# Two 16-head attentions on one core: both additions of a chunk together on VectorE, values ahead of the first maxima on TensorE

### Which function is being tuned?

```python
# first attention
scores = jnp.einsum('bhqd,bhkd->bhqk', q * scale, k)
scores = scores + ((1.0 - attention_mask) * -10000.0)[:, None, :, :]
probs = jax.nn.softmax(scores, axis=-1)
ctx = jnp.einsum('bhqk,bhkd->bhqd', probs, v)
...
# second attention
scores = jnp.einsum('bhqd,bhkd->bhqk', q, k) * scale[None, :, None, None]
scores = scores + _rel_bias(bias_table, tq, tk)[None]
scores = jnp.where(key_padding_mask[:, None, None, :], neg, scores)
attn = jax.nn.softmax(scores, axis=-1)
out = jnp.einsum('bhqk,bhkd->bhqd', attn, v)
out = out.transpose(0, 2, 1, 3).reshape(b, tq, DIM)
out = out @ Wo + bo
```

### What was edited?

TensorE, in a chunk with maxima, goes scores, values, first maxima, (output), sums, second maxima, third maxima; it was scores, first maxima, values, (output), second maxima, sums, third maxima. VectorE makes both additions one behind the other and then all reduces; the first reduce stood between the additions. The attention without additions keeps its order.

```diff
                     units = UNITS[i] if b + 1 < B else ()
                     scores(n)
-                    if units:
+                    if units and not adds:
                         maxima(b + 1, units[0])
                     if n:
                         values(n - 1)
+                    if units and adds:
+                        maxima(b + 1, units[0])
                     if wo and i == 1 and b:
                         output(b - 1)
-                    if units:
+                    if units and not adds:
                         maxima(b + 1, units[1])
                     if n:
                         sums(n - 1)
+                    if units and adds:
+                        maxima(b + 1, units[1])
                     if len(units) == 3:
                         maxima(b + 1, units[2])
...
                     add(n, 0)
-                    if units:
+                    if units and not adds:
                         reduce(b + 1, units[0])
                     add(n, 1)
+                    if units and adds:
+                        reduce(b + 1, units[0])
                     for u in units[1:]:
                         reduce(b + 1, u)
```

### What does the profiler show before the change?

The page is one execution under the profiler, slowest core; times in us unless marked ns, Lnnn a source line. Parts: engine busy times, 40 slices in busy tenths (PEclk is TensorE's granted clock), DMA queues, the critical chain, the costliest instruction groups (busy, mean ns, idle before and its releaser), DMA issues. The chain is left out here.

```text
span 1394.5 us, 20140 instructions
## 1 busy us (share of the span) xinstructions
PE 1241.9 (89%) x6923; PEld 573.0 (41%) x6923; DVE 873.9 (63%) x1393; ACT 659.3 (47%) x1248; POOL 566.0 (41%) x517
## 2 busy tenths in 40 slices
PE   5887879757997899999999999999859998878998
PEld 2223332234663344444444444444337763213443
DVE  3775857463335678886888688778374437423654
ACT  4354445463544656555566465545334435453222
POOL 1011210135740646665766567757407752110000
PEclk9899989868999999999999999999979999797999
DMA  9600030056924012222222222222051132000520
GB/s 262 243 1 12 28 100 1 1 220 216 394 116 158 1 23 56 52 46 47 46 54 47 45 52 56 46 46 54 17 201 50 54 87 81 0 1 1 132 68 16
DMA packets 65743, 109.11 MB, mean 78 GB/s; under 512 B 10430, under 2 KB 48702, under 8 KB 64894
## 3 DMA queue, kind: packets, MB, share of 16 engines
q1 hardware_dynamic: 53676, 93.78, 22.9%
q0 software_dynamic: 4544, 9.32, 2.4%
q10 hardware_dynamic: 7424, 4.72, 1.1%
HBM read 76.56 MB, written 11.04 MB: 63 GB/s over the span
## 5 line engine op out<-in xcount | busy, mean ns | idle before, releaser
L2522 PE MATMUL a_MS<-a_prob,a_V 128*64 128x512 f32 x512 | 115.4, 592 | 0.0
L2905 DVE TENSOR_REDUCE a_lat<-a_SP 128x2 f32<-128x1024 f32 x68 | 83.1, 1222 | 25.4 <-PE a_SP L2462 25.3
L3604 DVE TENSOR_REDUCE a_nm<-a_A 128x8 bf16<-128x616 f32 x84 | 66.7, 794 | 41.7 <-PE a_A L3287 41.7
L2747 ACT ACTIVATE a_lnd<-a_MS 128x256 f32<-128x256 f32 x31 | 11.9, 383 | 167.3 <-DVE a_clip L2821 153.8
L2503 PE MATMUL a_TP<-a_qn,a_kn 64*128 64x512 f32 x256 | 79.7, 613 | 0.0
L3818 POOL TENSOR_TENSOR a_on<-a_osb,a_rden 128x512 f32<-128x512 f32 x9 | 11.5, 1280 | 167.5 <-ACT a_osb L3487 167.5
L2905 DVE TENSOR_REDUCE a_lat<-a_MS 128x2 f32<-128x1024 f32 x60 | 73.4, 1223 | 3.7
L3032 POOL TENSOR_TENSOR a_on<-a_on,a_rden 128x512 f32<-128x512 f32 x31 | 39.3, 1267 | 87.2 <-DMA a_rden<-a_den_rows 87.2
L2734 ACT ACTIVATE a_prob<-a_TP 128x512 f32<-128x512 f32 x128 | 68.9, 589 | 10.3 <-PE a_TP L2507 10.1
L2734 ACT ACTIVATE a_prob<-a_QK 128x512 f32<-128x512 f32 x128 | 69.4, 598 | 3.0 <-PE a_QK L2507 1.9
L2503 PE MATMUL a_QK<-a_qn,a_kn 64*128 64x512 f32 x256 | 69.0, 590 | 0.0
(11 more groups left out here) (583 smaller groups left out, 3170.0 us busy)
## 6 DMA issues: line engine op xcount, KB each, us to landing
ring_w<-in_F_w SPq DMA_DIRECT2D x64, 512.0 KB, 15.1
a_rn<-a_rms_rows SPq DMA_DIRECT2D x116, 128.0 KB, 2.7
a_rden<-a_den_rows SPq DMA_DIRECT2D x62, 128.0 KB, 2.4
f_wide<-weight_rows SPq DMA_DIRECT2D x24, 256.0 KB, 5.3
a_maskT<-in_maskT SPq DMA_DIRECT2D x1, 2304.0 KB
a_biasT<-in_biasT SPq DMA_DIRECT2D x1, 2304.0 KB
f_b<-in_F_b SPq DMA_DIRECT2D x1, 2048.0 KB, 8.0
token_rows<-f_xtok ACTq DMA_DIRECT2D x8, 256.0 KB, 7.8
```

The lines of the kernel that those rows point to most:

```text
L2522: mm = nc.tensor.matmul(O[half(h), :], of(h), prob[0:n, 2 * k + h, :], start=k == 0, stop=k == NK - 1)
L2905: nc.vector.tensor_reduce(lat[:, g % 2, 2 * u:2 * u + 2], maxima_bank(g, u)[:, :, :], AX.X, ALU.max, negate=True).then_inc(s_used, 1)
L3604: nc.vector.tensor_reduce(nm[:, t, 64 * half:64 * half + 64].rearrange("p (a x) -> p a x", a=2)[:, :, 0:HQ], (OD if b == 0 and half else A ...
```

### How fast was the old version?

| | |
|---|---|
| time, median of 3 runs | 1390.43 us (1390.25 to 1393.52) |
| profiled execution | 1396.3 us, span 1394.5 us |
| TensorE matmul busy | 1241.9 us (89% of the span) |
| VectorE busy | 873.9 us (63%) |
| ScalarE busy | 659.3 us (47%) |
| additions of the first attention (L3622) | 24, 39.3 to 103.8 us, median 1220 ns |
| additions of the second attention (L3626) | 24, 201.5 to 271.5 us, median 1278 ns |
| ScalarE's exponentials of both (L3475), idle before them | 87.1 us, until an addition ended |

### What was predicted before the run?

The prediction took the VectorE-TensorE loop through one shared pair of PSUM banks for maxima to set the pace in both attentions. Its terms 8 + 9 + 3 gave +20 us, 1410 us, range 1403 to 1417.

### What happened to the run time?

The edit cost 1.7% of the run time.

| | before | after |
|---|---|---|
| time, median | 1390.43 us (5 runs, 1387.45 to 1393.52) | 1416.51 us (5 runs, 1412.55 to 1417.53) |
| ratio | | 1.0173, 95% interval 1.0156 to 1.019 |
| profiled execution | 1396.3 us, span 1394.5 us | 1412.55 us, span 1410.7 us |
| loop of the first attention, from its first addition to the first of the last batch | 39.26 to 94.34: 55.1 us | 38.85 to 102.91: 64.1 us |
| the same of the second attention | 201.53 to 255.81: 54.3 us | 210.91 to 277.32: 66.4 us |

The change costs 1.7%. In this pair of profiles the two loops, the only places that the change touches, are 9.0 and 12.1 us longer.

The account below looks back on a forecast made before the run.

Parts of the forecast that it names:

- +0.9 us a chunk in the first attention, 8 us: First attention, first addition to second reduce: 2.98 us becomes 3.85 as nothing hides the second unit's matmuls; nine chunks, +8 us.
- About +1.0 us a chunk in the second attention, 9 us: Second attention, same uncovered turn of the second unit: the wait is 0.91 us, about +1.0 a chunk, +9 over nine.
- Output, sums, maxima costs 1.4 us more in two chunks, 3 us: Second attention, middle chunk of batches 1 and 2: second maxima, behind output and sums, come about 1.4 us later; +3 us.
- Values ahead save nothing: Both attentions: values ahead of the maxima end no wait of the loop, so they save nothing; 0 us.
- The strongest way to the other side, scores paced by the second addition: Second addition ends about 0.7 us sooner; if it paced scores, eighteen chunks give back 13 us, 1378 us; faster: chance 0.04.
- The sum, +20 us: Whole kernel: 8 us from the first attention, 9 and 3 from the second, 20 us slower, 1410 us.

### Why was the prediction right, and what it left out?

The main cause: the units of maxima share one pair of PSUM banks, so TensorE makes a unit only when VectorE has reduced the one before. Before the change the second addition hid that turn (from the end of one reduce, over TensorE's matmuls, to the start of the next) for the second unit; with both additions ahead of the reduces it lies bare, 0.77 us a chunk in the first attention and 0.92 us in the second, in a loop that this chain paces. From the first addition to the second reduce of a chunk it is 3.84 us where it was 2.98. With VectorE's half of the change alone the same wait of 0.77 and 0.92 us appears, and the chunks at the full clock add up, by estimate, to 16 us more than before. With a single unit left in each chunk the new order's loops took 86.2 us and the old order's 88.9 us: the cost is gone when there is no second unit to wait. No run gave the units banks of their own.

How the difference is made up, from the lengths of chunks that ran at the full clock in the profiles; the last row is the rest, loop as measured less that sum:

| | before | after | difference |
|---|---|---|---|
| first attention, nine chunks | 3 x (5.65 + 5.58 + 5.60) = 50.5 | 3 x (6.52 + 6.46 + 6.47) = 58.4 | 7.9 |
| second, nine chunks | 3 x 5.89 + 5.71 + 2 x 6.39 + 3 x 5.66 = 53.1 | 3 x 6.90 + 6.72 + 2 x 8.08 + 3 x 6.67 = 63.6 | 10.5 |
| both at the full clock | 103.6 | 122.0 | 18.4 |
| both as measured | 105.9 and 104.8 (109.4 in a third profile) | 130.5 and 129.4 | 24.6 without the third, 23.2 with it |
| rest, in chunks with a lower granted clock | 2.3 and 1.2 (5.8) | 8.5 and 7.4 | about 6 without the third, 5 with it |

That the rest goes with the clock shows chunk by chunk. In the profiles of both kernels a chunk at a granted clock of 1.00 had the length of its kind within 0.03 us, also at a DMA share of 1.02 (6.48 us, in the first loop of the kernel after); the long ones had a lower clock, as 7.97 us at 0.79 where its kind takes 6.52, or 9.48 at 0.82 where it takes 8.08. In the two usual profiles of the kernel before nearly all of the rest lies in the first chunk of a loop, where TensorE has no values and sums yet; in the kernel after the two first chunks have about 3 us of it (with the length of the same chunk in later batches taken as theirs) and the others 5.3 and 4.4. The 24.6 us lie near the 25 to 26 us of the medians, but the profiled executions as wholes differ by 21.4 us, since those of the kernel after were 3.2 us shorter outside the loops; the rest of the difference of the medians stands in no profile.

- *+0.9 us a chunk in the first attention, 8 us.* Right: 7.9 us.
- *About +1.0 us a chunk in the second attention, 9 us.* Right where there is no output projection (6.90 against 5.89). In the two chunks with one only 0.35 us came of this wait, 6.74 us with the sums put back behind the second maxima against 6.39 before, since the chunk before the change already carried waits for the output. That makes 7 x 1.0 + 2 x 0.35 = 7.7 us.
- *Output, sums, maxima costs 1.4 us more in two chunks, 3 us.* Right: with the sums put back the chunk fell from 8.08 to 6.74 us, 1.34 us each.
- *Values ahead save nothing.* Too mild. With TensorE's new order alone the kernel took 1405.99 us, +13 us: with VectorE in its old order the first reduce waits 0.67 us for maxima that now stand behind the values, and the output chunks take 8.35 us. In the whole change the first of these waits is hidden behind the second addition: the first reduce follows it with no wait. But once the additions stand together the new order of TensorE costs less than the old: with VectorE's half alone the kernel took 1426.49 us, more than with both. At the full clock its loops would be the shorter ones (119.6 us by estimate against 122.0), so what it lost goes with the clock: TensorE idled 1.62 us in one piece and was granted half the clock for 6.6 us behind it, in two batches alike.
- *The strongest way to the other side, scores paced by the second addition.* It did not hold, since the second unit's turn ends later. It shows when that turn is gone: with one unit a chunk the first chunk of a batch takes 3.81 us in the new order and 4.50 in the old, the 0.7 us named. The last chunk of a batch takes 4.89 against 4.56, and both loops together are shorter by 2.7 us, of which some 1.1 is one chunk of the old order at a lower clock.
- *The sum, +20 us.* At the full clock it is 18.4 us. The term that was missing is the granted clock, 5 to 6 us. The prediction took every duration from chunks at the full clock and let the share of low clock stand as it was. But the waits that it counted are idle time of TensorE too: its busy share in the loops went from 0.88 (92.5 of 104.8 us) to 0.78 (101.6 of 130.5), and the granted clock of a loop from 0.97 to 1.00 in two of three profiles of the kernel before to 0.87 to 0.95 in those of the kernel after. One chunk ran 7.97 instead of 6.52 us after idle pieces of 0.62 and 0.90 us. That the waits brought the clock down is argued from this and not shown. A lower busy share does not do it by itself: with one unit a chunk in the old order the second loop was granted 1.00 with TensorE busy 0.79 of it (37.07 of 46.93 us), through idle pieces of 0.72, 0.46 and 0.87 us in one chunk. The time lay inside the range, half a microsecond from its upper end, and since the range left the clock out, that was in part luck.

The Trainium skill, "TensorE: Matmul & The Clock Gate", Part 1, says that the throttled state is the default and that activity releases it. The trace of the kernel with VectorE's half alone agrees that the clock falls behind idle time and comes back behind work: it stood at 0.98, TensorE was idle for 1.62 us, the next 6.6 us were granted 0.50, which is 1.2 of 2.4 GHz, with TensorE busy for 6.58 of them, and the 4.9 us after those 0.85. Why the units share one pair of banks can be read beside the Trainium skill, "PSUM — Partial Sum Buffer", Specifications (TRN2), which gives eight banks for each partition: the kernel's buffers take four for the scores, two for the maxima and two for output and sums.

Not settled is what decides which chunks fall to the lower clock: outside the first chunk of a loop they were mostly other ones in the two profiles of the kernel after, and no run held the clock while the waits stayed.

### What carries over to other kernels?

Two engines that hand one buffer back and forth need other work between the turns: count the turns of a chunk, and see for each what the waiting engine does meanwhile. Moving independent work of the same engine together can uncover the turns that it hid. And when a change adds idle time to TensorE in a loop that runs near its full clock, allow for the clock as well: here 18 us at the full clock were 25 as measured in the two loops, and with VectorE's half of the change alone 16 us (an estimated 119.6 us at the full clock against 103.6) were 32 (137.0 us against 105.4, the mean of two profiles). Take more than one profile of each kernel before you add up such a difference: the first pair had the loops 21 us apart, the later ones 24.6.

### What was not expected of the hardware?

- The granted clock fell behind idle pieces of TensorE of under a microsecond, in some chunks and not in others with the same pieces: 0.62 and 0.90 us idle, and the two matmuls of 308 columns behind took 0.69 instead of 0.45 us.
- A half of a change may cost more than the whole. With both additions together but values and sums left in their places, TensorE was granted 0.81 in the first loop and was busy for 54.7 us with the work that took 44.4 us at 0.97 in the kernel before, and the kernel took 1423 to 1430 us in four runs against 1413 to 1422 us in nine for the whole change.
